# Five of sixteen transposed-probability copies on VectorE in the last three slots of a two-layer decoder

## The chip, the cores and the metric

One Trainium2 chip, eight cores, one launch. All cores run the same program on their own inputs. The time of a run is the device time of the slowest core, in microseconds. A profile shows one execution on the slowest core (core 3 here), as a span from its first to its last instruction.

## What is computed

The reference is a two-layer decoder over x of shape (8, 256, 128), one batch element per core. Layer 0 adds a minimal-LSTM scan, a cross-attention and a mixture of experts; layer 1 adds a gated linear attention, an mLSTM block and a second mixture of experts. The part that the change touches is the cross-attention of layer 0, with 16 heads of 8 channels:

```python
scores = jnp.einsum('bhqd,bhkd->bhqk', q, k)
distance_bias = -jnp.log(distances + 1e-09) * jnp.abs(distance_scaling)
scores = scores + distance_bias[:, None, :, :]
attn = jax.nn.softmax(scores, axis=-1)
out = jnp.einsum('bhqk,bhkd->bhqd', attn, v)
...
keep = rank < capacity
```

The rank of a token within an expert counts the tokens of all batch elements, so every core needs the routing of all eight. Each core therefore runs the layer-0 attention for all eight batch elements, its own first.

## The kernel before

The eight batch elements are eight **slots** (SLOTS). Each slot has 16 **units** (UNITS): two query tiles of 128 rows times eight pairs of heads; units are numbered 0 to 127 through the kernel. A unit goes through five steps on three engines:

- TensorE computes the two score matrices of 128x256 into one of two score banks (`scores`, L897);
- VectorE adds the distance bias to each half and takes its minimum (L1393, two instructions with a small read-out each);
- ScalarE exponentiates the two halves into `prob` (L693);
- TensorE transposes the four 128x128 blocks into one of two TURN banks (`turn_probs`, L916);
- ScalarE or VectorE copies that bank, 128x512, to `pT` in SBUF (`turned_copy`, L680 on ScalarE, L1376 on VectorE). For two units together TensorE then multiplies by the values (`weigh`, L938).

The function `copied_by_act` decides who copies a unit. Before the change VectorE copies units 0 and 1 of each slot and ScalarE the fourteen others.

The five engines run their own programs in order. Those orders come from generators, one per activity, which are merged by due times in units of a slot (`together`, `course`, `unit_at`); within one generator the order is fixed. In step u of the attention, TensorE's generator does `scores(u + 2)`, then, when u is odd, `weigh` for units u-5 and u-4, then `turn_probs(u - 2)`. VectorE's does the two bias instructions of unit u and then, if VectorE is the one that copies it, the copy of unit u-3. ScalarE's does the two exponentials of u and then the copy of u-3. Other activities (the scan of a later slot, L1289 to L1303; projections; the outcome of the slot before, L971; layer 0's experts, L1020, L729, L1518, L1001) come in between.

Waits tie the steps. `scores(u)` waits until VectorE has done the bias of unit u-2, as the two share a bank:

```python
if unit >= 2:
    pe.wait_ge(s_biased.sem, unit - 1)
```

`turn_probs(u)` waits for the exponentials of u and for the copy of u-2; `weigh` waits for the copies of both its units. A copy of u waits for the transposes of u, on whichever engine it stands:

```python
dve.wait_ge(p_turned.sem, unit + 1)
if unit >= PT_RING:
    dve.wait_ge(pv_done.sem, (unit - PT_RING) // 2 + 1)
nc.vector.tensor_copy(pT[:, unit % PT_RING], bank[TURN + unit % 2][:]).then_inc(pT_dve.sem, 1)
```

Each of an expert's up-projections (L1020) is squashed by ScalarE (L729) and multiplied by VectorE (L1518), and its down-projection (L1001) waits for VectorE's second product.

Of the kernel before, what the change touches and what calls it, by code (L numbers as in the profile page):

```python
# [37 lines left out]
UNITS = NT * (H // 2)  # L38
# [13 lines left out]

TURN_LAG, COPY_LAG, WEIGH_LAG = 2, 3, 4

ACT_COPIES = (2, 3, 4, 5, 6, 7, 8, 9, 10, 11, 12, 13, 14, 15)


HV = HD + 1
# [18 lines left out]


def copied_by_act(unit):
    return unit % UNITS in ACT_COPIES  # L80


def together(*lanes):
# [25 lines left out]
def decoder(nc, a, out):  # L109
    with ExitStack() as ctx:  # L110
# [3 lines left out]
        def sig(name, per):  # L114
            return Signal(nc, ctx, name, per)
# [199 lines left out]
        s_biased = sig("s_biased", UNITS)  # L315
        p_ready = sig("p_ready", UNITS)
        p_turned = sig("p_turned", UNITS)
        pT_dve = sig("pT_dve", UNITS - len(ACT_COPIES))
        pT_act = sig("pT_act", len(ACT_COPIES))
        pv_done = sig("pv_done", QUADS)  # L320
        value_ready = sig("value_ready", 1)
        heads_psum = sig("heads_psum", 1)
# [64 lines left out]
        def unit_at(unit):  # L387
            return unit / UNITS
# [239 lines left out]
        def _(act):  # L628
# [46 lines left out]
            def attention():  # L675
                def turned_copy(unit):
                    act.wait_ge(p_turned.sem, unit + 1)
                    if unit >= PT_RING:
                        act.wait_ge(pv_done.sem, (unit - PT_RING) // 2 + 1)
                    nc.scalar.copy(pT[:, unit % PT_RING], bank[TURN + unit % 2][:]).then_inc(pT_act.sem, 1)  # L680

                for unit in range(ALL_UNITS):
                    yield unit_at(unit)
                    k, u = divmod(unit, UNITS)
                    qt, hp = divmod(u, H // 2)
                    act.wait_ge(s_biased.sem, unit + 1)
                    if unit >= PROB_RING:
                        act.wait_ge(p_turned.sem, unit - PROB_RING + 1)
                    for j in range(2):
                        if j == 1:  # L690
                            yield unit_at(unit + 0.57)
                        col = qt * H + 2 * hp + j
                        last = nc.scalar.activation(prob[:, unit % PROB_RING, j], sc[:, unit % SC_RING, j], ACT.Exp, scale=-1.0,  # L693
                                                    bias=mneg[:, k % 2, col:col + 1])
                    last.then_inc(p_ready.sem, 1)
                    yield unit_at(unit + 0.58)
                    if unit >= COPY_LAG and copied_by_act(unit - COPY_LAG):
                        turned_copy(unit - COPY_LAG)
                for unit in range(ALL_UNITS, ALL_UNITS + COPY_LAG):
                    yield unit_at(unit + 0.37)  # L700
                    if copied_by_act(unit - COPY_LAG):
                        turned_copy(unit - COPY_LAG)
# [96 lines left out]
        def _(pe):  # L799
            def tok(n):  # L800
                return slice(n * P, (n + 1) * P)

            def half(n):
                return slice(n * S, (n + 1) * S)
# [82 lines left out]
            def attention():  # L887
                def scores(unit):
                    k, u = divmod(unit, UNITS)
                    qt, hp = divmod(u, H // 2)  # L890
                    if u == 0:
                        pe.wait_ge(qr_in.sem, qr_in.at(k, qr_in.per))
                    if unit >= 2:
                        pe.wait_ge(s_biased.sem, unit - 1)
                    for j in range(2):
                        h = 2 * hp + j
                        last = nc.tensor.matmul(bank[SCORE + unit % 2][:, half(j)], qr[:, k % 2, h, tok(qt)], kr[:, k % 2, h, :],  # L897
                                                start=True, stop=True)
                    last.then_inc(s_psum.sem, 1)

                def wait_copied(unit):

                    k, u = divmod(unit, UNITS)
                    by_act = sum(copied_by_act(n) for n in range(u + 1))
                    if copied_by_act(unit):
                        pe.wait_ge(pT_act.sem, pT_act.at(k, by_act))
                    else:
                        pe.wait_ge(pT_dve.sem, pT_dve.at(k, u + 1 - by_act))

                def turn_probs(unit):  # L910
                    pe.wait_ge(p_ready.sem, unit + 1)
                    if unit >= 2:
                        wait_copied(unit - 2)
                    for j in range(2):
                        for kt in range(NT):
                            last = nc.tensor.transpose(bank[TURN + unit % 2][:, tok(NT * j + kt)], prob[:, unit % PROB_RING, j, tok(kt)], ident[:])  # L916
                    last.then_inc(p_turned.sem, 1)

                def weigh(quad):

                    k, q = divmod(quad, QUADS)
                    qt, t = divmod(q, H // 4)
                    if q == 0:
                        pe.wait_ge(v_ready.sem, v_ready.at(k, 1))
                        if k >= 1:

                            pe.wait_ge(value_ready.sem, k)
                    wait_copied(2 * quad)
                    wait_copied(2 * quad + 1)
                    for kt in range(NT):  # L930
                        for h in range(4 * t, 4 * t + 4):
                            r, g, m = SPOT[h]
                            unit, j = 2 * quad + (h % 4) // 2, h % 2
                            first = kt == 0 and h == FIRST_IN_GROUP[g]
                            left = (h + 1) * GROUP - m * HV
                            window = v_pad[:, k % V_RING, kt].rearrange("p h c -> p (h c)")[:, left:left + GROUP]
                            to = r * S + qt * P
                            last = nc.tensor.matmul(bank[VALUE][g * GROUP:(g + 1) * GROUP, to:to + P], window,  # L938
                                                    pT[:, unit % PT_RING, tok(NT * j + kt)], start=first, stop=kt == NT - 1,
                                                    tile_position=(0, g * GROUP), skip_group_check=True)  # L940
                    last.then_inc(pv_done.sem, 1)

                yield unit_at(-1)
                scores(0)
                scores(1)
                for unit in range(ALL_UNITS + WEIGH_LAG):
                    yield unit_at(unit)
                    if unit + 2 < ALL_UNITS:
                        scores(unit + 2)
                    yield unit_at(unit + 0.38)  # L950
                    if WEIGH_LAG < unit and (unit - WEIGH_LAG) % 2 == 1:
                        weigh((unit - WEIGH_LAG) // 2)
                    yield unit_at(unit + 0.19)
                    if TURN_LAG <= unit < ALL_UNITS + TURN_LAG:
                        turn_probs(unit - TURN_LAG)
# [826 lines left out]
```

## Time and profile before

| what | value |
|---|---|
| median of 3 runs | 352.73 us (352.0 to 352.75) |
| the profiled execution's own time | 351.78 us |
| its span on core 3, the slowest | 350.0 us (the eight cores: 347.8 to 350.0) |
| TensorE matmul busy | 316.4 us, 90% of the span |
| VectorE busy | 238.1 us, 68% |
| ScalarE busy | 241.8 us, 69% |
| GpSimd busy | 69.6 us, 20% |
| chain that ended last | TensorE 63%, VectorE 13%, ScalarE 9% |

The span is what the profile covers; the execution's own time is 1.78 us longer. Matmuls are pipelined and their ends are modelled, so the time from one matmul's start to the next one's is the better measure of TensorE's pace. An average over the span mixes stages: the attention of slots 0 to 7 fills the time from about 44 to 262 us, and after it come the rest of layer 0's experts and layer 1.

### The profile page before, as it was taken

The page shows a single profiled execution, that of the slowest core. Times are in us where ns is not written, and L with a number is a line of the kernel's source. Part 1 is how long each engine was busy: PE and PEld are TensorE (multiplying, and loading weights), DVE is VectorE, ACT ScalarE, POOL GpSimd, SP SyncE. Part 2 cuts the span into 40 slices and gives each one's busy share as a digit, 9 for nine tenths or more (in the row PEclk, how much of TensorE's full clock was granted, in tenths as well). Part 3 has the DMA queues.
Part 4 walks back from the last instruction along what each step waited for, and adds up shares of the span by engine and source line. Part 5 has one row for each costly group of instructions (what it writes and reads, how often), then busy time and mean ns, then how long its engine had stood idle before and what let it go on. Part 6 is the DMA issues. An engine that isn't in the chain of part 4 may idle for free.

```text
span 350.0 us, 8391 instructions; the slowest of 8 cores (347.8 to 350.0 us)
## 1 busy us (share of the span) xinstructions
PE 316.4 (90%) x2823; PEld 255.3 (73%) x2823; DVE 238.1 (68%) x974; ACT 241.8 (69%) x559; POOL 69.6 (20%) x94
## 2 busy tenths in 40 slices
PE   5955498999999999999999999999988998898996
PEld 3643375787677877877877877788857786687996
DVE  4165568969989979988978987677638584454212
ACT  1583059999999899999989989987972214305451
POOL 4141232232350241213214113000000130120000
PEclk9698769999999999999999999999999999769999
DMA  6803705926717505705303404934040000000000
GB/s 168 286 1 90 164 3 147 276 79 158 191 51 159 142 12 131 188 21 129 70 1 104 96 1 114 239 90 120 0 122 3 0 0 2 0 0 2 2 2 15
DMA packets 26115, 29.57 MB, mean 84 GB/s; under 512 B 2764, under 2 KB 21460, under 8 KB 24792
## 3 DMA queue, kind: packets, MB, share of 16 engines
q1 hardware_dynamic: 26072, 29.03, 32.8%
q8 instruction: 23, 0.38, 0.5%
q14 instruction: 20, 0.16, 0.2%
HBM read 24.70 MB, written 4.33 MB: 83 GB/s over the span
## 4 chain that ended last, share of the span: by engine, by line
PE 63%; DVE 13%; ACT 9%; issue 7%; DMA 4%; POOL 1%; SPq 1%; DVEq 0%; ACTq 0%; POOLq 0%
PE bank L916 12%; PE bank L1001 8%; PE bank L938 8%; PE bank L836 6%; PE bank L897 5%; PE bank L810 5%; ACT prob L693 4%; PE bank L1185 4%; PE bank L1020 3%; DMA kr<-bounce_k 2%; PE bank L845 2%; PE bank L815 2%; DVE mix L1393 2%; DVE mix L1289 2%; DVE mix L1295 1%
## 5 line engine op out<-in xcount | busy, mean ns | idle before, releaser
L693 ACT ACTIVATE prob<-mix,mneg 128x256 f32<-128x256 f32 x256 | 120.4, 512 | 7.0 <-DVE mneg L1393 6.9
L1393 DVE CUSTOM_DVE_ANT_0 mix<-bank,nb 128x256 f32<-128x256 f32 x256 | 97.2, 418 | 20.4 <-PE bank L897 14.7
L916 PE MATMUL bank<-rnn_pack,prob 128*128 128x128 f32 x512 | 80.7, 280 | 0.1
L680 ACT COPY pT<-bank 128x512 f32<-128x512 f32 x112 | 65.2, 582 | 4.9 <-PE bank L916 4.4
L916 PEld LDWEIGHTS bank<-rnn_pack,prob 128*128 128x128 f32 x512 | 57.0, 141 | 14.7 <-issue 12.0
L897 PE MATMUL bank<-kr,qr 72*128 72x256 bf16 x256 | 49.6, 276 | 2.2 <-DMA kr<-bounce_k 2.0
L938 PE MATMUL bank<-pT,v_pad 128*32 128x128 f32 x1024 | 41.2, 278 | 3.1 <-ACT pT L680 3.0
L938 PEld LDWEIGHTS bank<-pT,v_pad 128*32 128x32 f32 x1024 | 24.3, 109 | 18.7 <-issue 10.6
L810 PE MATMUL bank<-idle_zeros 128*128 128x256 f32 x122 | 32.7, 424 | 2.2 <-POOL phalf L517 1.3
L836 PE MATMUL bank<-n_rnn_xnT,rnn_pack 128*128 128x256 f32 x96 | 31.5, 439 | 2.2 <-ACT mix L649 1.2
L897 PEld LDWEIGHTS bank<-kr,qr 72*128 72x128 bf16 x256 | 25.0, 100 | 8.9 <-DMA kr<-bounce_k 2.2
L1001 PE MATMUL bank<-w_down,hid 128*128 128x128 f32 x256 | 31.1, 275 | 0.0
L1001 PEld LDWEIGHTS bank<-w_down,hid 128*128 128x128 f32 x256 | 30.2, 192 | 0.4
L810 PEld LDWEIGHTS bank<-idle_zeros 128*128 128x128 f32 x122 | 25.8, 217 | 6.5 <-POOL phalf L517 1.3
L649 ACT ACTIVATE mix<-bank,b_rnn_half 128x256 f32<-128x256 f32 x48 | 21.0, 478 | 8.5 <-PE bank L836 8.1
L836 PEld LDWEIGHTS bank<-n_rnn_xnT,rnn_pack 128*128 128x128 f32 x96 | 18.3, 221 | 5.9 <-ACT mix L649 2.6
L792 ACT ACTIVATE hid<-bank,later_pack 128x256 f32<-128x256 f32 x32 | 13.1, 476 | 11.8 <-PE bank L1185 11.7
L1393 DVE DVE_READ_ACCUMULATOR2_ANT mneg<- 128x1 f32 x256 | 21.1, 83 | 0.0
L1675 DVE SCALAR_TENSOR_TENSOR x_e<-bank,gate,x_e 128x128 f32<-128x128 f32 x16 | 5.0, 347 | 20.1 <-PE bank L1001 20.1
L635 ACT COPY n_rnn_xnT<-bank 128x256 f32<-128x256 f32 x10 | 3.8, 380 | 20.1 <-PE bank L815 20.0
L563 POOL TENSOR_TENSOR mix<-mix,qk_p 128x512 f32<-128x512 f32 x7 | 8.1, 1161 | 47.5 <-DVE qk_p L1341 47.5
L845 PE MATMUL bank<-rnn_pack,mix 128*128 128x128 f32 x64 | 9.9, 303 | 8.1 <-DVE mix L1300 8.1
(254 smaller groups left out, 460.2 us busy)
## 6 DMA issues: line engine op xcount, KB each, us to landing
qr<-bounce_q SPq DMA_DIRECT2D x24, 192.0 KB
kr<-bounce_k SPq DMA_DIRECT2D x24, 192.0 KB
w_up<-in_w_up SPq DMA_DIRECT2D x8, 512.0 KB, 8.3
w_down<-in_w_down SPq DMA_DIRECT2D x8, 512.0 KB, 10.0
nb<-in_dist SPq DMA_DIRECT2D x8, 256.0 KB, 6.9
bounce_q<-qk_p SPq DMA_DIRECT2D x8, 192.0 KB, 2.4
bounce_k<-qk_p SPq DMA_DIRECT2D x8, 192.0 KB, 2.5
later_pack<-in_later_pack SPq DMA_DIRECT2D x1, 1028.5 KB
```

The source lines that it names most:

```text
L649: last = nc.scalar.activation(dst[:, e], gate_bank(k, g)[:, e * S:(e + 1) * S], ACT.Tanh, bias=b_rnn_half[:, g * EH + e:g * EH + e + 1], s ...
L680: nc.scalar.copy(pT[:, unit % PT_RING], bank[TURN + unit % 2][:]).then_inc(pT_act.sem, 1)
L693: last = nc.scalar.activation(prob[:, unit % PROB_RING, j], sc[:, unit % SC_RING, j], ACT.Exp, scale=-1.0, bias=mneg[:, k % 2, col:col + 1])
L810: nc.tensor.matmul(bank[idle][:, 0:S], idle_zeros[:, 0:P], idle_zeros[:], start=True, stop=True)
L836: last = nc.tensor.matmul(gate_bank(k, g)[:, half(e)], w_rnn[:, c * P:(c + 1) * P], n_rnn.xnT[:], start=True, stop=True)
L845: last = nc.tensor.matmul(bank[RNN][:, tok(n)], hT[:, e, tok(n)], wd_rnn[:, e], start=(e == 0), stop=(e == EH - 1))
L897: last = nc.tensor.matmul(bank[SCORE + unit % 2][:, half(j)], qr[:, k % 2, h, tok(qt)], kr[:, k % 2, h, :], start=True, stop=True)
L916: last = nc.tensor.transpose(bank[TURN + unit % 2][:, tok(NT * j + kt)], prob[:, unit % PROB_RING, j, tok(kt)], ident[:])
L938: last = nc.tensor.matmul(bank[VALUE][g * GROUP:(g + 1) * GROUP, to:to + P], window, pT[:, unit % PT_RING, tok(NT * j + kt)], start=first, ...
L1001: last = nc.tensor.matmul(to[:, tok(n)], hid[:, e % HID_RING, c, tok(n)], w_down[:, e, c], start=(c == 0), stop=(c == FC - 1))
L1185: last = nc.tensor.matmul(bank[2 * (e % 2) + c2][:, half(c)], w_up[:, e, f:f + P], n_moe.xnT[:], start=True, stop=True)
L1393: last = nc.vector.tensor_tensor_reduce(sc[:, unit % SC_RING, j], bank[SCORE + unit % 2][:, j * S:(j + 1) * S], nb[:, k, qt], 1.0, BIG, AL ...
```

## The change

In slots 5, 6 and 7, VectorE also copies units 5, 9 and 13 of the slot: nine copies in all leave ScalarE's program and enter VectorE's (units 85, 89, 93, 101, 105, 109, 117, 121 and 125). TensorE waits for the same copies as before, on counts made anew. Nothing else changes; from here on the changed file's line numbers are four or five higher.

```diff
-ACT_COPIES = (2, 3, 4, 5, 6, 7, 8, 9, 10, 11, 12, 13, 14, 15)
+DVE_COPIES = ((0, 1),) * 5 + ((0, 1, 5, 9, 13),) * 3
...
 def copied_by_act(unit):
-    return unit % UNITS in ACT_COPIES
+    return unit % UNITS not in DVE_COPIES[unit // UNITS]
+
+
+def copies_by_act(units):
+
+    return sum(copied_by_act(n) for n in range(units))
...
-        pT_dve = sig("pT_dve", UNITS - len(ACT_COPIES))
-        pT_act = sig("pT_act", len(ACT_COPIES))
+        pT_dve = sig("pT_dve", 1)
+        pT_act = sig("pT_act", 1)
...
                 def wait_copied(unit):
 
-                    k, u = divmod(unit, UNITS)
-                    by_act = sum(copied_by_act(n) for n in range(u + 1))
+                    by_act = copies_by_act(unit + 1)
                     if copied_by_act(unit):
-                        pe.wait_ge(pT_act.sem, pT_act.at(k, by_act))
+                        pe.wait_ge(pT_act.sem, by_act)
                     else:
-                        pe.wait_ge(pT_dve.sem, pT_dve.at(k, u + 1 - by_act))
+                        pe.wait_ge(pT_dve.sem, unit + 1 - by_act)
```

VectorE's program at the end of slot 5, before: the second half of unit 96's bias, three routing steps and the first half of unit 97's bias (each half is an ISA row and its read-out; `mix` is the scratch that holds the biased scores, `bank` a PSUM bank, `nb` the distance bias, `mneg` the row's minimum).

```order
L1393 ISA mix,mneg<-bank,nb 128x256
L1393 ISA mneg 128x1
L1415 TENSOR_TENSOR cmp_gt<-cmp_gt,cmp_eq 128x128
L1418 TENSOR_REDUCE cnt<-cmp_gt 128x16
L1459 TENSOR_SCALAR sel_other<-cnt,att_pack 128x16
L1393 ISA mix,mneg<-bank,nb 128x256
L1393 ISA mneg 128x1
```

The same place now:

```order
L1397 ISA mix,mneg<-bank,nb 128x256
L1397 ISA mneg 128x1
L1419 TENSOR_TENSOR cmp_gt<-cmp_gt,cmp_eq 128x128
L1422 TENSOR_REDUCE cnt<-cmp_gt 128x16
L1463 TENSOR_SCALAR sel_other<-cnt,att_pack 128x16
L1380 COPY pT<-bank 128x512
L1397 ISA mix,mneg<-bank,nb 128x256
L1397 ISA mneg 128x1
```

The copy of unit 93 stands ahead of the bias of unit 97, for whose end TensorE's `scores(99)` waits.

VectorE's program late in slot 6, before: the routing steps, the two halves of unit 113's bias, and the product for an expert.

```order
L1418 TENSOR_REDUCE cnt<-cmp_gt 128x16
L1459 TENSOR_SCALAR sel_other<-cnt,att_pack 128x16
L1393 ISA mix,mneg<-bank,nb 128x256
L1393 ISA mneg 128x1
L1393 ISA mix,mneg<-bank,nb 128x256
L1393 ISA mneg 128x1
L1518 SCALAR_TENSOR_TENSOR hid<-hid,bank 128x512
```

The same place now:

```order
L1422 TENSOR_REDUCE cnt<-cmp_gt 128x16
L1463 TENSOR_SCALAR sel_other<-cnt,att_pack 128x16
L1380 COPY pT<-bank 128x512
L1397 ISA mix,mneg<-bank,nb 128x256
L1397 ISA mneg 128x1
L1397 ISA mix,mneg<-bank,nb 128x256
L1397 ISA mneg 128x1
L1522 SCALAR_TENSOR_TENSOR hid<-hid,bank 128x512
```

The copy of unit 109 stands ahead of the bias of unit 113 and of the expert's product `hid`. On ScalarE the matching copies are gone from behind the exponentials of the third unit after; the programs of TensorE, GpSimd and SyncE keep their order.

## Rows read from the trace of the kernel before

**Rows 1.** Windows by stretch: us, busy us of PE, PEld, DVE, ACT, POOL, PEclk, DMA share, GB/s.

```profile
212.40:239.20 26.80, 26.33 (x290) 21.36 (x291) 19.61 (x85) 24.59 (x57) 0.64 (x3) 1.00 0.68 173
...
239.20:262.00 22.80, 21.23 (x258) 16.73 (x256) 12.17 (x55) 18.95 (x43) 0.22 (x1) 1.00 0.19 55
...
300.00:304.00 4.00, 2.61 (x13) 2.15 (x12) 2.44 (x6) 2.70 (x9) 1.64 (x4) 0.73 0.00 0
```

**Rows 2.** Tile pT from 180 to 265 us: the copies, and TensorE's waits for them.

```profile
L680 ACT COPY pT<-bank x45: 560/586/620, 180.3 to 259.8; 128x512 f32<-128x512 f32 x45
...
L1376 DVE COPY pT<-bank x6: 691/692/692, 183.9 to 238.1; 128x512 f32<-128x512 f32 x6
...
  PE bank L938: 2.3, 4
```

**Rows 3.** Timeline of slot 0, unit 1: start us, us, engine, line, what.

```profile
51.76 0.60 PE L916 MATMUL bank<-rnn_pack,prob 128*128 128x128 f32 x4
...
52.39 0.69 DVE L1376 COPY pT<-bank 128x512 f32<-128x512 f32 x1 [0.27 <-PE bank L916]
...
53.00 0.41 DVE L1393 CUSTOM_DVE_ANT_0 mix<-bank,nb 128x256 f32<-128x256 f32 x1
...
53.82 0.11 PEld L897 LDWEIGHTS bank<-kr,qr 72*128 72x128 bf16 x2 [0.28 <-DVE mneg L1393]
```

**Rows 4.** Timeline of PE, slot 6, unit 101: transposes, next scores but one, next weighing.

```profile
217.45 0.66 PE L916 MATMUL bank<-rnn_pack,prob 128*128 128x128 f32 x4
...
218.60 0.38 PE L897 MATMUL bank<-kr,qr 72*128 72x256 bf16 x2
...
219.45 0.64 PE L938 MATMUL bank<-pT,v_pad 128*32 128x128 f32 x16 [0.47 <-ACT pT L680]
```

**Rows 5.** Timeline of PE, slot 5, unit 93: the same three.

```profile
206.95 0.65 PE L916 MATMUL bank<-rnn_pack,prob 128*128 128x128 f32 x4
...
208.10 0.39 PE L897 MATMUL bank<-kr,qr 72*128 72x256 bf16 x2
...
210.93 0.64 PE L938 MATMUL bank<-pT,v_pad 128*32 128x128 f32 x16 [0.40 <-ACT pT L680]
```

**Rows 6.** Timelines of PE and DVE, slot 5, unit 85: transposes, the scan, scores.

```profile
192.29 0.66 PE L916 MATMUL bank<-rnn_pack,prob 128*128 128x128 f32 x4
...
192.41 1.27 DVE L1300 TENSOR_TENSOR_SCAN mix<-mix 128x256 f32<-128x256 f32 x2
...
194.80 0.38 PE L897 MATMUL bank<-kr,qr 72*128 72x256 bf16 x2
```

**Rows 7.** Timelines of PE and DVE, slot 6, unit 109: transposes, expert product, down-projection.

```profile
230.69 0.66 PE L916 MATMUL bank<-rnn_pack,prob 128*128 128x128 f32 x4
...
231.10 0.68 DVE L1518 SCALAR_TENSOR_TENSOR hid<-hid,bank 128x512 f32<-128x512 f32 x1
...
232.07 1.95 PE L1001 MATMUL bank<-w_down,hid 128*128 128x128 f32 x16
```

**Rows 8.** Timelines of PE and ACT, slot 7, units 117 and 121.

```profile
245.87 0.66 PE L916 MATMUL bank<-rnn_pack,prob 128*128 128x128 f32 x4
...
247.37 0.52 ACT L693 ACTIVATE prob<-mix,mneg 128x256 f32<-128x256 f32 x1
...
248.66 0.60 ACT L680 COPY pT<-bank 128x512 f32<-128x512 f32 x1
...
249.49 0.60 PE L916 MATMUL bank<-rnn_pack,prob 128*128 128x128 f32 x4
...
252.60 0.66 PE L916 MATMUL bank<-rnn_pack,prob 128*128 128x128 f32 x4
```

**Rows 9.** Timeline of PE: a down-projection behind the scores of unit 110.

```profile
224.25 1.95 PE L1001 MATMUL bank<-w_down,hid 128*128 128x128 f32 x16
```

**Rows 10.** Timelines of SP and PE: slot 7's last key transfer issued, its scores begin.

```profile
217.19 0.42 SPq L466 DMA_DIRECT2D kr<-bounce_k  x1
...
228.28 0.38 PE L897 MATMUL bank<-kr,qr 72*128 72x256 bf16 x2
```

## The prediction

> **What bounds the kernel now.** I read the windows first, cut at the ends of the slots that the change touches. From 212.40 to 239.20 us TensorE is busy for 26.33 of 26.80 us and ScalarE for 24.59; from 239.20 to 262.00 TensorE for 21.23 of 22.80, ScalarE for 18.95, VectorE for only 12.17 [rows 1]. So TensorE sets the pace, ScalarE is close behind, and VectorE looks idle enough for more copies. Next I read the tile that the change is about: from 180 to 265 us TensorE stood for 2.3 us, in four waits, until ScalarE had copied pT [rows 2]. That is what the change can win back at most, if nothing else is lost.
>
> What VectorE's idle share doesn't show is where in its program the copy stands, so I read the timeline of slot 0, where VectorE copies unit 1 with nothing in between. The transposes start at 51.76. VectorE stood for 0.27 us until they were done and began the copy at 52.39, 0.63 after their start. The bias of unit 5, queued behind the copy, began at 53.00, 0.61 later. TensorE's scores of unit 7 wait for that bias and began at 53.82, after an idle 0.28 us that ended on VectorE [rows 3]. From transposes to those scores: 2.06 us; from the copy's start: 1.43.
>
> Without such a copy TensorE is quicker. In slot 6 the transposes of unit 101 start at 217.45 and the scores of unit 107, the same two steps later, at 218.60: 1.15 us [rows 4]. So a copy on VectorE holds TensorE for 2.06 - 1.15 = 0.91 us wherever only the next scores and transposes lie between. The mechanism is the order of a queue: VectorE has run ahead, the copy makes it stand until TensorE has transposed, and the next bias, which could have been done long before, comes after. The two score banks leave TensorE just that much lead.
>
> **The change part by part.** Each moved copy takes 0.586 us off ScalarE and puts 0.691 us on VectorE [rows 2]; nine make 5.3 us less and 6.2 us more, off the path by themselves. TensorE's program and its waits for copies keep their order, and so do GpSimd's and SyncE's; the new counts cost nothing, as each wait remains one wait. What counts is each copy's place. The scores that are held up are those of unit n+6 for a copy of unit n.
>
> - Unit 85: the copy stands behind the scan, which ends at 192.41 + 1.27 = 193.68, when the transposes are long done; plus 1.43 the scores could start at 195.11, against 194.80 before [rows 6]: **0.3 us**.
> - Units 89 and 105: a down-projection of 1.95 us lies between transposes and held scores (one of the two is in [rows 9]). That covers 0.91: **0**. Without it each would cost 0.9.
> - Unit 93: transposes at 206.95, scores 1.15 later at 208.10 [rows 5]: **0.9 us**. The weighing at 210.93 stood for 0.40 until ScalarE's copy; this doesn't take up the loss, since ScalarE's next exponentials wait for the same bias and it comes late with the rest.
> - Unit 101: 0.91 on the scores; but the weighing behind them waited for 0.47 until ScalarE had copied this very unit [rows 4], and that wait goes: **0.4 us**.
> - Unit 109: behind the copy stand the two halves of unit 113's bias and then an expert's product, for which the down-projection waits. Copy from 230.69 + 0.63 = 231.32, bias done 1.43 later at 232.75 at the latest, product of 0.68 until 233.43; TensorE wanted it at 232.07 [rows 7]. From 0.91 (the scores alone) to 1.36; I take **1.3 us**, nearer the product, which is last in its queue.
> - Unit 117: an up-projection lies between, which all but covers the held scores; but ScalarE's exponentials of unit 121 can start only at 245.87 + 2.06 = 247.93, not 247.37. Then the copy of 118 starts 0.56 after 248.66 and ends at 249.8, and the transposes that wait for it were at 249.49 [rows 8]: **0.3 us**.
> - Unit 121: transposes at 252.60 [rows 8], nothing but one pair between: **0.9 us**. ScalarE's chain to the slot's end moves with it.
> - Unit 125: last copy but two, VectorE in place of ScalarE at 0.691 for 0.586: **0.1 us**.
>
> Sum: 0.3 + 0.9 + 0.4 + 1.3 + 0.3 + 0.9 + 0.1 = **4.2 us**. The projection of slot 7's queries and keys also stands behind unit 93's copy, some 2 us later. Its last transfer is issued at 217.19 and slot 7's scores begin at 228.28 [rows 10], 11 us later: covered. If not, it would cost those 2 us at most.
>
> The profiled execution took 351.78 us, 0.95 below the median. Added to the first the sum gives 356.0, to the median **356.9 us**, which I forecast.
>
> Both ends: a later wait for ScalarE could swallow part after all. The 0.40 behind unit 93 leaves 0.5 of it, of 2.3 us of waits some 1.4 lie at the end of slot 7 and could swallow the 0.9 and 0.1 there, unit 117's 0.3 may vanish and unit 109 cost the scores alone: 0.3 + 0.5 + 0.4 + 0.9 = 2.1, or 354.8. At the other end each of the seven places without cover costs a full 0.91, unit 109 1.36: 6 x 0.91 + 1.36 = 6.8, or 359.5.
>
> A rule to weigh is one on TensorE's clock. In the last slot TensorE is idle for 1.57 of 22.80 us and the granted clock is 1.00, the 2.4 GHz level, throughout [rows 1]; so more waits of about this size leave it there, and I add nothing. The Trainium skill, "TensorE: Matmul & The Clock Gate", section "A second HAM failure mode: psum-queue depth-cycling", says that small idle gaps between groups of matmuls that cycle through PSUM banks made the gate swing between its levels; by that rule the sum would be that of the last rival below, 6.4 us, where by the row it stays at 4.2. This trace does not show the rule at work at such gaps.
>
> **The rivals.**
>
> *ScalarE's relief wins* (faster). ScalarE is busy for 24.59 of 26.80 us, and TensorE waits for its copies four times [rows 1, 2]. If the nine copies free it and VectorE takes them in its idle time, up to 2.3 us go: 350.4 us, 351.6 with half. It decides at one point: the bias behind the copy must be done within 1.15 us of the transposes' start, or at least 0.91 us of other matmuls must lie between. Slot 0 measures 2.06 [rows 3], and only two of nine places have the cover. Chance 0.10.
>
> *Loss and relief cancel*: 352.0 to 353.4, as all waits for ScalarE go and the stalls are half of what I add. Chance 0.05.
>
> *Small loss*: a later wait swallows most stalls, 0.7 to 2.1 us remain: 353.4 to 354.8. Chance 0.07.
>
> *The clock falls too*: from 300 to 304 us TensorE worked for 2.61 of 4.00 us and the granted clock averaged 0.73 [rows 1], a loss of 1.1 us of clock. Were that to happen once in each of slots 6 and 7, 2.2 us come on top: 359.1. Against it stands the clock of 1.00 above. This is where the skill's rule would lead. Chance 0.04.
>
> That the change does not do what it says is excluded: the copies stand in VectorE's program where the text of the change shows them.
>
> **How the numbers follow.** The forecast case, 354.8 to 359.5, has 0.74. A measurement of this kernel can tell about 0.2% (0.7 us) from no change. Faster: 0.10 (the first rival); same: 0.05; slower: 0.74 + 0.07 + 0.04 = 0.85. The range takes in the small loss, my case and the falling clock, 353.4 to 359.5, with 0.85; some of it I expect to leak past my bounds.
>
> **What would show each step.** TensorE's work is unchanged; its idle time in front of the scores (L897's new line), put down to VectorE's read-out of the bias, should appear after units 93, 101, 109 and 121, about 0.9 us each, and not after 89 and 105. VectorE's copies at the new places should start 0.03 us after the transposes' recorded end, as in slot 0 (51.76 + 0.60, then 52.39 [rows 3]), with VectorE idle before. The down-projection behind unit 109 should wait for the product of VectorE. The three stretches of slots 5 to 7 together should be about 4 us longer, and those before and after as they were. I am wrong if VectorE comes to the copies after the transposes are done, if the scores do not wait there, or if TensorE's waits for ScalarE shrink by more than the new ones add.

## The result, and the profile after

The changed kernel takes 357.76 us (median of 4 runs) against 352.51 us (4 runs) for the kernel before: a ratio of 1.0142, with a 95% interval of 1.0121 to 1.0163, so 4.3 to 5.7 us slower. One of the four runs of the changed kernel, of 370.22 us, fell in a slow state and is left out of the ratio. The forecast was 356.9 us in a range of 353.4 to 359.5.

The first thing to read is how little the totals say. These are groups of the page of the changed kernel (line, engine, operation, tiles, count, then busy us, mean ns, and idle us in front with what ended it):

```profile
PE 318.2 (89%) x2823; PEld 255.2 (72%) x2823; DVE 243.2 (68%) x983; ACT 238.0 (67%) x550; POOL 69.9 (20%) x94
...
L698 ACT ACTIVATE prob<-mix,mneg 128x256 f32<-128x256 f32 x256 | 120.3, 512 | 16.4 <-DVE mneg L1397 15.8
...
L685 ACT COPY pT<-bank 128x512 f32<-128x512 f32 x103 | 59.8, 581 | 4.9 <-PE bank L920 4.6
L902 PE MATMUL bank<-kr,qr 72*128 72x256 bf16 x256 | 50.0, 279 | 6.7 <-DVE mneg L1397 3.4
...
L1380 DVE COPY pT<-bank 128x512 f32<-128x512 f32 x25 | 17.2, 689 | 16.0 <-PE bank L920 16.0
```

The same two groups, scores and VectorE's copies, in the kernel before:

```profile
L897 PE MATMUL bank<-kr,qr 72*128 72x256 bf16 x256 | 49.6, 276 | 2.2 <-DMA kr<-bounce_k 2.0
...
L1376 DVE COPY pT<-bank 128x512 f32<-128x512 f32 x16 | 11.0, 690 | 7.3 <-PE bank L916 7.3
```

VectorE is busy for the same 68% as before, and ScalarE's share has fallen from 69% to 67%. TensorE was idle for 6.7 us in front of the scores (L902), 3.4 of them until VectorE's read-out of the bias; before, it was 2.2, 2.0 of them for a transfer. VectorE's 25 copies cost 17.2 us of work and 16.0 us of standing still until TensorE had transposed, where 16 copies stood for 7.3. That standing costs nothing by itself, as VectorE has time to spare; what it costs depends on what is queued behind the copy.

Next, where the time lies. I took the start of every pair's weighing in TensorE's timeline, after the change (core 5, now the slowest) and before (core 3), and subtracted. Up to the weighing of units 82 and 83 the difference between the two cores is a constant 1.23 us, and from there on it grows. These are the increases by place (us). The row of a unit takes in the weighing of its own pair and those behind it, up to but not including the pair of the next row. The other columns are the experiments below, worked out in the same way, and other cores of after and of three of the experiments give the same within 0.02 at each place:

```
unit   after   e1     e2     e3     e4     e5     e6     e7     e8     e9    e10    e11
 85     0.21   0.58   0.00   0.22   0.00   0.00   0.84   0.00  -0.01   0.00  -0.01  -0.01
 89     0.00   0.00   0.00  -0.01  -0.01   0.00   0.00  -0.01   0.00   0.00   0.00   0.01
 93     0.94  -0.29   0.01   0.01  -0.35   0.00   0.01  -0.28  -0.29  -0.30  -0.29   0.01
101     0.44   0.39  -0.01   0.00  -0.54   0.00  -0.14  -0.55  -0.54  -0.54  -0.53   0.01
105    -0.10  -0.16  -0.01  -0.01  -0.02  -0.01   0.20  -0.02  -0.01  -0.01   0.00   0.01
109     1.52   0.00   0.01   0.51   0.00   1.52   0.80   0.01   0.00   0.00   0.01   0.00
117     0.52   0.01   0.00   0.01   0.01   0.00   0.73   0.00   0.00   0.01   0.00   0.52
121     0.92  -0.36  -0.01   0.00  -0.43   0.00  -0.01   0.01   0.21   0.00  -0.35   0.01
125     0.10   0.10   0.00  -0.01  -0.07  -0.01   0.00   0.09   0.09  -0.01   0.05  -0.01
sum     4.55   0.27  -0.01   0.72  -1.41   1.50   2.43  -0.75  -0.55  -0.85  -1.12   0.55
```

The 4.55 us of this trace are also the difference between the medians of the eight cores' spans (349.3 before, 353.85 after), and they lie inside the interval of the times. Now the places. Unit 93, timelines of TensorE and VectorE (start, us, engine, line, what, idle in front), to hold against [rows 5]:

```profile
208.39 0.66 PE L920 MATMUL bank<-rnn_pack,prob 128*128 128x128 f32 x4
...
209.09 0.69 DVE L1380 COPY pT<-bank 128x512 f32<-128x512 f32 x1 [1.72 <-PE bank L920]
209.69 0.41 DVE L1397 CUSTOM_DVE_ANT_0 mix<-bank,nb 128x256 f32<-128x256 f32 x1
...
210.38 0.08 DVE L1397 DVE_READ_ACCUMULATOR2_ANT mneg<- 128x1 f32 x1
...
210.52 0.39 PE L902 MATMUL bank<-kr,qr 72*128 72x256 bf16 x2 [0.81 <-DVE mneg L1397]
...
213.31 0.65 PE L942 MATMUL bank<-pT,v_pad 128*32 128x128 f32 x16 [0.36 <-ACT pT L685]
```

VectorE had nothing to do for 1.72 us and stood in front of the copy. In the kernel before it did the bias of the same unit, 97, ahead of TensorE's transposes (206.95 there):

```profile
205.88 0.42 DVE L1393 CUSTOM_DVE_ANT_0 mix<-bank,nb 128x256 f32<-128x256 f32 x1
```

From transposes to held scores it is now 210.52 - 208.39 = 2.13 us, against 1.15 before. The last row is the wait for ScalarE that might have swallowed the loss: 0.40 before, 0.36 now, so it came late with the rest.

Unit 109, the dearest place, to hold against [rows 7]:

```profile
233.41 0.66 PE L920 MATMUL bank<-rnn_pack,prob 128*128 128x128 f32 x4
...
234.11 0.69 DVE L1380 COPY pT<-bank 128x512 f32<-128x512 f32 x1 [0.97 <-PE bank L920]
...
235.40 0.68 DVE L1522 SCALAR_TENSOR_TENSOR hid<-hid,bank 128x512 f32<-128x512 f32 x1
...
235.54 0.39 PE L902 MATMUL bank<-kr,qr 72*128 72x256 bf16 x2 [0.81 <-DVE mneg L1397]
236.23 2.02 PE L1005 MATMUL bank<-w_down,hid 128*128 128x128 f32 x16 [0.30 <-DVE hid L1522]
```

One late copy shows up as two waits: 0.81 us for the bias, and behind it 0.30 for the product that was third in the queue.

Unit 117, where the loss reaches TensorE by way of ScalarE, to hold against [rows 8]; a second fence has the held scores behind unit 121:

```profile
252.21 0.51 ACT L698 ACTIVATE prob<-mix,mneg 128x256 f32<-128x256 f32 x1 [0.96 <-DVE mneg L1397]
...
253.50 0.57 ACT L685 COPY pT<-bank 128x512 f32<-128x512 f32 x1
...
254.22 0.63 PE L920 MATMUL bank<-rnn_pack,prob 128*128 128x128 f32 x4 [0.21 <-ACT pT L685]
```

```profile
258.05 0.69 DVE L1380 COPY pT<-bank 128x512 f32<-128x512 f32 x1 [2.23 <-PE bank L920]
...
259.48 0.39 PE L902 MATMUL bank<-kr,qr 72*128 72x256 bf16 x2 [0.81 <-DVE mneg L1397]
```

And the relief that was hoped for: the tile pT from 183 to 270 us, to hold against [rows 2].

```profile
L685 ACT COPY pT<-bank x35: 562/573/596, 182.9 to 265.6; 128x512 f32<-128x512 f32 x35
L1380 DVE COPY pT<-bank x15: 661/691/692, 185.1 to 263.5; 128x512 f32<-128x512 f32 x15
...
  PE bank L942: 2.0, 4
```

Nine copies left ScalarE, and TensorE's weighings still stand for 2.0 us in four waits (2.3 before). The wait of 0.47 behind unit 101 is gone, and a new one has come, for VectorE's own copy of unit 125:

```profile
263.53 0.69 DVE L1380 COPY pT<-bank 128x512 f32<-128x512 f32 x1 [1.91 <-PE bank L920]
...
264.37 0.64 PE L942 MATMUL bank<-pT,v_pad 128*32 128x128 f32 x16 [0.20 <-DVE pT L1380]
```

The windows of slots 6 and 7, cut at the same work as [rows 1] (there 26.80 and 22.80 us long):

```profile
214.78:243.44 28.66, 26.74 (x290) 21.22 (x291) 21.33 (x88) 23.40 (x54) 1.19 (x3) 1.00 0.63 171
243.44:267.78 24.34, 21.66 (x258) 16.57 (x256) 13.95 (x58) 17.50 (x40) 0.22 (x1) 1.00 0.16 45
```

The same 290 and 258 matmuls, 1.86 and 1.54 us more time, and the granted clock still 1.00.

### The profile page after: what moved, and what is told of

It is laid out like the page before. It is cut to its first block, busy times and chain, and to the rows that moved or that the text cites. A ratio compares the mean times of both kernels' runs of the same rounds, so it can differ in the third digit from the quotient of the medians.

```text
span 356.0 us, 8391 instructions; the slowest of 8 cores (352.1 to 356.0 us)
## 1 busy us (share of the span) xinstructions
PE 318.2 (89%) x2823; PEld 255.2 (72%) x2823; DVE 243.2 (68%) x983; ACT 238.0 (67%) x550; POOL 69.9 (20%) x94
## 4 chain that ended last, share of the span: by engine, by line
PE 65%; DVE 11%; ACT 10%; issue 7%; DMA 5%; SPq 1%; POOL 1%; DVEq 0%; ACTq 0%; POOLq 0%
PE bank L920 12%; PE bank L1005 8%; PE bank L942 8%; PE bank L841 6%; PE bank L902 6%; PE bank L815 5%; PE bank L1189 4%; ACT prob L698 3%; PE bank L1024 3%; DMA kr<-bounce_k 2%; DVE mix L1397 2%; DMA rnn_pack<-in_rnn_pack 2%; PE bank L820 2%; PE bank L975 1%; ACT nb L662 1%
## 5 line engine op out<-in xcount | busy, mean ns | idle before, releaser
L685 ACT COPY pT<-bank 128x512 f32<-128x512 f32 x103 | 59.8, 581 | 4.9 <-PE bank L920 4.6
L902 PE MATMUL bank<-kr,qr 72*128 72x256 bf16 x256 | 50.0, 279 | 6.7 <-DVE mneg L1397 3.4
L902 PEld LDWEIGHTS bank<-kr,qr 72*128 72x128 bf16 x256 | 24.6, 101 | 14.9 <-DVE mneg L1397 5.3
L1380 DVE COPY pT<-bank 128x512 f32<-128x512 f32 x25 | 17.2, 689 | 16.0 <-PE bank L920 16.0
```

## The experiments

The theory: a copy that stands in VectorE's queue ahead of a bias costs what the bias comes late by, less what TensorE can do meanwhile, place by place. The rivals: VectorE's load itself; a loss that doesn't add up by places; and, for the missing gain, that ScalarE's relief is worth much and is only masked.

All edits are against the changed kernel. The kernel before is measured beside each group of experiments, on three chips: 352.12 us for e1 to e4, 352.20 for e5 to e8, 353.46 for e9 to e11.

**e1: each copy one bias later.** VectorE has then done the bias that TensorE needs before it comes to the copy.

```diff
+LATE_COPIES = (85, 89, 93, 101, 105, 109, 117, 121, 125)
...
-                    if unit >= COPY_LAG and not copied_by_act(unit - COPY_LAG):
-                        turned_copy(unit - COPY_LAG)
+                    for n in (unit - COPY_LAG - 1, unit - COPY_LAG):
+                        if n >= 0 and not copied_by_act(n) and n + COPY_LAG + (n in LATE_COPIES) == unit:
+                            turned_copy(n)
```

> The same nine copies on VectorE, each one bias later in its program: the copy of unit n stands behind the bias of unit n+4, where the change has it ahead. Queue theory (the loss comes from the bias of n+4 standing behind a copy that waits for the transposes): the stalls of 0.8 us at the scores after units 93, 101, 109 and 121 go, and so does the wait of the down-projection for the expert's product after unit 109; what is left is ScalarE's relief. The waits for ScalarE's copies behind 93, 101 and 121 (0.40, 0.47 and 0.65 us before) should mostly go: 351.0 to 352.0 us, 0.5 to 1.5 below the kernel before. Rival (nine copies are simply too much for VectorE, or its copies are too slow, 0.69 against 0.58 us): the time stays near the changed kernel's, 356 to 358 us.

Measured: 351.95 us against 352.12, ratio 0.9995 (0.998 to 1.0011). The same nine copies on the same engine, and the whole loss is gone. But the expected gain of 0.5 to 1.5 us did not come either, and the trace says why. Timelines of this run at units 85 (first row) and 101:

```profile
195.65 0.65 PE L943 MATMUL bank<-pT,v_pad 128*32 128x128 f32 x16 [0.52 <-DVE pT L1381]
...
218.66 0.69 DVE L1525 SCALAR_TENSOR_TENSOR hid<-hid,bank 128x512 f32<-128x512 f32 x1 [1.31 <-ACT hid L735]
219.26 0.68 DVE L1381 COPY pT<-bank 128x512 f32<-128x512 f32 x1
...
220.09 0.65 PE L943 MATMUL bank<-pT,v_pad 128*32 128x128 f32 x16 [0.86 <-DVE pT L1381]
```

At unit 101 the later copy fell behind an expert's product, for which VectorE stood 1.31 us until ScalarE had squashed; now the weighing waits for the copy. So 0.29, 0.16 and 0.36 us were won at 93, 105 and 121, and 0.58, 0.39 and 0.10 lost at 85, 101 and 125: 0.27 on the whole.

**e2: only the two covered places**, units 89 and 105, at the change's own place in the queue.

```diff
-DVE_COPIES = ((0, 1),) * 5 + ((0, 1, 5, 9, 13),) * 3
+DVE_COPIES = ((0, 1),) * 5 + ((0, 1, 9), (0, 1, 9), (0, 1))
```

> Only the two copies that have a down-projection between the transposes and the scores held up: units 89 and 105 on VectorE, the seven others back on ScalarE. Queue theory: no stall, 352.3 to 352.8 us, within 0.2 us of the kernel before (the wait of 0.13 us for the copy of unit 104 may go). Rival (each moved copy costs alike, 5.2 us over nine): 2 x 0.58 = 1.2 us slower, 353.7 us.

Measured: 352.06 us against 352.12, ratio 0.9999 (0.998 to 1.0018), and no shift at any place. The down-projection covers them.

**e3: the load without the wait.** ScalarE keeps its copies; at the nine places VectorE does an addition of 128x512 on top, into a tile that nobody reads.

```diff
-DVE_COPIES = ((0, 1),) * 5 + ((0, 1, 5, 9, 13),) * 3
+DVE_COPIES = ((0, 1),) * 8
+EXTRA = (85, 89, 93, 101, 105, 109, 117, 121, 125)
...
+                    if unit - COPY_LAG in EXTRA:
+                        nc.vector.tensor_tensor(spare[:], nb[:, unit // UNITS], nb[:, unit // UNITS], ALU.add)
```

> All copies stay as in the kernel before; VectorE does nine additions of 128x512 in SBUF, with no wait and to a tile that nobody reads, at the places where the change puts its copies. They are work on top of the reference's. Queue theory: VectorE's extra time of 0.5 to 0.7 us at each place is hidden, as VectorE runs ahead; only the place after unit 85, where VectorE has no lead behind the scan, and the expert's product after 109 may cost up to 0.3 us each: 352.5 to 353.2 us. Rival (VectorE's load is the cause): like the change, 356 to 358 us.

Measured: 353.3 us against 352.12, ratio 1.003 (1.0011 to 1.0049), a little above the expectation; the trace has 0.72 us of it, 0.22 at unit 85, where VectorE is busy with the scan, and 0.51 at unit 109. Timelines of DVE and PE there:

```profile
231.17 0.68 DVE L1404 TENSOR_TENSOR spare<-nb 128x512 f32<-128x512 f32 x1
...
232.46 0.68 DVE L1528 SCALAR_TENSOR_TENSOR hid<-hid,bank 128x512 f32<-128x512 f32 x1
...
233.28 2.02 PE L1007 MATMUL bank<-w_down,hid 128*128 128x128 f32 x16 [0.28 <-DVE hid L1528]
```

The addition is as long as a copy, and at the other seven places it costs nothing. The difference between an addition and a copy there is that the copy waits for TensorE. At unit 85 the addition costs what the copy costs (0.22 against 0.21): there it is VectorE's work behind the scan that is paid for, not a wait, and at unit 109 the work is 0.51 of the 1.52.

**e4: relief alone.** The nine copies are left out altogether, on both engines, and so are TensorE's waits for them; the weighing of these units reads what an earlier unit left.

```diff
-DVE_COPIES = ((0, 1),) * 5 + ((0, 1, 5, 9, 13),) * 3
+DVE_COPIES = ((0, 1),) * 8
+LEFT_OUT = (85, 89, 93, 101, 105, 109, 117, 121, 125)
...
-    return unit % UNITS not in DVE_COPIES[unit // UNITS]
+    return unit not in LEFT_OUT and unit % UNITS not in DVE_COPIES[unit // UNITS]
```

> The nine copies are left out altogether: neither ScalarE nor VectorE copies these units, and the weighing of them reads what an earlier unit left in the buffer. It shows what ScalarE's relief alone is worth. Queue theory: TensorE's waits for ScalarE of 0.40, 0.47 and 0.65 us go in the main, 1.0 to 1.6 us: 351.0 to 351.7 us; the last wait of the slot, for unit 127, stays. Rival (ScalarE is the bound in these slots, so nine copies of 0.47 us from issue to issue come off the path): 4.2 us, 348.3 us.

Measured: 350.84 us against 352.12, ratio 0.996 (0.9938 to 0.9982); 1.41 us by the trace, nearly all at units 93, 101 and 121. That is the ceiling of what these nine places can bring, whoever copies, as long as the other copies stay with ScalarE: the waits for ScalarE that stay belong to those.

**e5: unit 109 alone**, as in the change.

```diff
+DVE_COPIES = ((0, 1),) * 6 + ((0, 1, 13), (0, 1))
```

> Of the nine copies only the one of unit 109 moves, at the change's place: ahead of the bias of unit 113 and of the expert's product. Queue theory, from the step of the changed kernel's trace there: the scores of unit 115 stall 0.8 us, the down-projection 0.3 more on VectorE's product, together 1.4 to 1.6 us behind unit 109 and nothing elsewhere: 353.5 to 353.8 us against 352.1. Rival (the loss grows with the number of copies, evenly): 5.2 / 9 = 0.6 us, 352.7.

Measured: 354.47 us against 352.20, ratio 1.006 (1.0039 to 1.0082); 1.52 us at this place, as in the whole change, nothing anywhere else. The time lies 0.7 us above the expected range; the interval of the ratio (1.4 to 2.9 us) takes in the expected 1.4 to 1.6. This place costs the same with and without the other eight.

**e6: the units before them**, 4, 8 and 12 of each slot.

```diff
+DVE_COPIES = ((0, 1),) * 5 + ((0, 1, 4, 8, 12),) * 3
```

> As many copies as in the change, but of units 4, 8 and 12 of slots 5 to 7 in place of 5, 9 and 13. For an even unit the weighing of two units, 0.57 us, lies between its transposes and the scores held up, so 1.72 us of room in place of 1.15 against the 2.06 that the copy and bias take, and the first expert's up-projections cover more of them. Queue theory: no stall of 0.8 us; 0.2 to 0.3 us at units 104 and 116, where only the weighing lies between; about 0.9 us at unit 84, whose copy stands ahead of slot 7's scan; some 0.4 us won behind units 92 and 100 by ScalarE's relief: 352.3 to 353.6 us. Rival (nine more copies on VectorE cost the same wherever they stand): 357 us.

Measured: 354.39 us against 352.20, ratio 1.0065 (1.004 to 1.0089): 0.8 us above the expected range. (In the table its units stand in the rows of the next odd ones.) The cost behind unit 84 was expected (0.9, and it is 0.84). What I had missed is that the queue has another reader than the scores at units 108 and 116: they cost 0.80 us where nothing was expected, and 0.73 in place of 0.2 to 0.3. Timelines of this run at units 84, 108 and 116:

```profile
196.40 1.13 PE L850 MATMUL bank<-rnn_pack,mix 128*128 128x128 f32 x8 [1.08 <-DVE mix L1304]
...
235.42 2.02 PE L1005 MATMUL bank<-w_down,hid 128*128 128x128 f32 x16 [0.30 <-DVE hid L1522]
...
248.60 0.69 DVE L1380 COPY pT<-bank 128x512 f32<-128x512 f32 x1 [3.05 <-PE bank L920]
249.21 0.41 DVE L1397 CUSTOM_DVE_ANT_0 mix<-bank,nb 128x256 f32<-128x256 f32 x1
...
249.90 0.68 DVE L1522 SCALAR_TENSOR_TENSOR hid<-hid,bank 128x512 f32<-128x512 f32 x1
...
250.63 1.13 PE L1024 MATMUL bank<-n_moe_xnT,w_up 128*128 128x256 f32 x4 [0.21 <-DVE hid L1522]
```

At 84 the copy stands ahead of the scan, at 108 and 116 ahead of an expert's product, and these are what TensorE waits for at the end. Of the 0.4 us expected from ScalarE's relief, 0.14 came (row 101).

**e11: unit 117 alone**, run with e9 and e10, for a term of the sum that was 0.2 us off.

```diff
+DVE_COPIES = ((0, 1),) * 5 + ((0, 1), (0, 1), (0, 1, 5))
```

> Only unit 117 is copied by VectorE in addition, at the place that the change gives it. If its cost is its own, weighings from 118/119 on come 0.5 us later, as in the changed kernel (predicted 0.3): 352.6 to 352.9 with a kernel before of 352.2. Rival: the 0.5 came there from the copies of 113 to 121 together, and alone it costs 0.3 or less, as predicted.

Measured: 353.61 us against 353.46, ratio 0.9993 (0.9971 to 1.0015), which can't tell 0.3 from 0.5 (-1.0 to +0.5 us). The trace can: 0.11 at its first weighing and 0.41 at the next, 0.52 in all, as in the change. The cost is the place's own.

**e7 to e10: only the places that give something.** e4 and e1 name them: 93, 101 (by a late copy of 100, which stands ahead of the product) and the end of slot 7.

```diff
+DVE_COPIES = ((0, 1),) * 5 + ((0, 1, 13), (0, 1, 4), (0, 1, 10))
+LATE_COPIES = (93, 100, 122)
```

> Three copies only, each placed by the traces so that it relieves ScalarE ahead of one of TensorE's waits and holds up nothing: units 93, 100 and 122, each behind the bias of the fourth unit after. The waits of 0.40, 0.47 and 0.65 us behind units 93, 101 and 121 should shrink by 0.36, 0.5 and 0.43, as they did where the copies were left out: 1.2 to 1.4 us faster than the kernel before, 350.7 to 350.9 us, as fast as with nine copies left out. If VectorE's copy of unit 100 holds up a bias that TensorE waits for, 0.4 us less.

e8 adds unit 121 to it:

> The same with unit 121 as well, behind the bias of unit 125: ScalarE has one copy less in its chain to the end of slot 7. If ScalarE's chain sets the end of the slot, the wait behind units 122 and 123 (0.65 us before) goes wholly: up to 0.2 us faster than the version with three; if the scores set it by then, 0.06 us slower, as behind unit 121 in the late version.

Measured: e7 351.4 us against 352.20, ratio 0.9979 (0.9965 to 0.9993); e8 351.6, 0.9985 (0.9968 to 1.0001). Both miss their expectation, which was 1.2 to 1.4 us for e7 and from 0.06 less to 0.2 more than that for e8; by the trace they win 0.75 and 0.55, and e8's interval takes in no change. 93 and 100 gave 0.28 and 0.55, near the expected 0.36 and 0.5; 122 gave nothing at its place and cost 0.09 behind it, and with 121 beside it the place lost 0.21. So the gains at the end of slot 7 do not simply add up. In e7's timeline of TensorE (core 4) the wait behind unit 121 has only changed its name:

```profile
254.05 0.63 PE L921 MATMUL bank<-rnn_pack,prob 128*128 128x128 f32 x4 [0.74 <-DVE pT L1381]
```

So e9 leaves 122 on ScalarE, `LATE_COPIES = (93, 100)`:

> Of the nine and the three, only units 93 and 100 are copied by VectorE, each one bias later than in the change. Additive theory: the run with three late copies had shifts of +0.06 and -0.42 at unit 93 and -0.54 at unit 100, and +0.10 behind unit 122; without 122 the sum is -0.9, so 0.9 us faster than the kernel before, 351.2 to 351.5. Rival: the steps depend on one another, and ScalarE's chain at the slot's end needs 122 on VectorE to keep the gain: 0.5 us faster or less.

and e10 takes 121 instead, `DVE_COPIES = ((0, 1),) * 5 + ((0, 1, 13), (0, 1, 4), (0, 1, 9))` with `LATE_COPIES = (93, 100, 121)`:

> Units 93, 100 and 121 on VectorE, each one bias later. By the run in which all nine stood late, unit 121 gives +0.06 and then -0.42, and nothing at the tail's 0.10 if the copy of 122 is not on VectorE: sum -0.9 - 0.36 = -1.3, so 350.8 to 351.2. Rival: the gain at 121 in that run came from 117 or 125 being on VectorE too (they took ScalarE's work there), and 121 alone gives nothing: as with two copies, 351.2 to 351.5.

Measured, on a chip on which the kernel before took 353.46 us: e9 352.02, ratio 0.9956 (0.9937 to 0.9974); e10 351.49, ratio 0.9933 (0.9906 to 0.9959). Both absolute times miss their expectation upward, with the kernel before 1.3 us higher than beside the other experiments. By the trace e9 wins 0.85 us and e10 1.12, with 0.35 from unit 121, which its rival had at nothing. The ratios give more (1.4 us at the least for e10). So does e11's, measured beside them: 0.25 us faster by the ratio, 0.55 slower by the trace. All three lie 0.7 to 1.3 us to the same side, so the likelier source is what they share, the time of the kernel before on that chip; this is not shown. The tile pT of e10, 180 to 264 us, shows the relief that the change was without:

```profile
L1381 DVE COPY pT<-bank x9: 686/692/693, 184.4 to 253.0; 128x512 f32<-128x512 f32 x9
...
  PE bank L943: 1.2, 2
  PE bank L921: 0.3, 1
```

Two waits of the weighings are left of four, with three copies moved in place of nine. e10 is faster than the kernel before by its interval, and so faster than the changed one.

## Why the prediction was right, and where its sum was off

**The mechanism** held at every place it was claimed for. VectorE reached the copies early and stood (1.72, 0.97 and 2.23 us in the rows above), the held scores stood 0.81 us each after 93, 101, 109 and 121, and nothing was lost at 89 and 105. e1 takes the order away and leaves the load: the loss goes. e3 leaves the load and takes the wait away: 0.72 us of 4.55 stay, at units 85 and 109. What I did not vary is the number of score banks; that two of them set TensorE's lead is argued from the program alone.

**The terms.** The sum was 4.2 us and the trace has 4.55.

- Units 93 and 121: 0.9 predicted, 0.98 and 0.97 at the scores. The price came from slot 0, where the transposes took 0.60 us [rows 3]; here they take 0.66, so that 2.06 becomes 2.13 (unit 93 above).
- Unit 101: 0.4 predicted, 0.44. Scores late by the full stall, the wait for ScalarE [rows 4] gone.
- Unit 85: 0.3 predicted, 0.21; unit 125: 0.1 and 0.10; unit 105: 0, and 0.10 won.
- Unit 109: **1.3 predicted, 1.52.** The product began where the sum put it (235.40 less the 2.72 by which this core is late until then is 232.68; predicted 232.75 at the latest). It ended at 236.08, and the down-projection began at 236.23. I had let the reader start the moment the writer ends; the 0.15 us between them was missing. That makes 236.23 - 2.72 - 232.07 = 1.44, and the down-projection itself took 2.02 us, not 1.95. The choice of 1.3, where the sum gave 1.36, took off another 0.06.
- Unit 117: **0.3 predicted, 0.52.** The same omission: the copy of 118 ended at 254.07, on the time scale of the kernel before 254.07 - 4.24 = 249.83, as forecast (249.8), and the transposes began 0.15 later, at 254.22. The up-projection did not cover the held scores whole either: 0.11 leaked through (e11), of which the prediction made nothing. But that is no second term: it lies within the 0.52, as the end of ScalarE's copy set when the transposes began.

The two terms that were off, 0.22 each, outweigh the others. The 4.2 was too small mainly by what it takes to hand over, twice; 0.09 and 0.10 too much at units 85 and 105 made up for part of it by luck.

**The rivals.** ScalarE's relief was put at up to 2.3 us from [rows 2]. e4 measures it: 1.41, even if nobody copies. So it could not have paid for the stalls, and in the change only a fraction was seen (the wait behind 101). Loss and relief did not cancel, since the relief is at three places only (e4's column) and the loss at six and a little at a seventh. A later wait that swallows the loss did not come: the one behind unit 93 stayed at 0.36.

The clock did not fall: 1.00, the 2.4 GHz level, in both windows above, with TensorE standing 1.92 and 2.68 us in them. The Trainium skill, "TensorE: Matmul & The Clock Gate", section "A second HAM failure mode: psum-queue depth-cycling", tells of a bf16 kernel in which small idle gaps between groups of matmuls that cycle through PSUM banks made the clock gate swing. This trace, with four gaps of 0.81 us in front of the scores and a granted clock of 1.00, does not show that here.

## What to carry to other kernels

Before moving work to an idle engine, look up what stands behind the new place in that engine's program. An instruction that has to wait makes what stands behind it late, however idle the engine is (VectorE was busy for 68% here, and the scores after unit 93 came 0.98 us later), and the price is the lateness of the first thing that another engine needs, less what that engine can do meanwhile. Put it one producer later if its own reader can wait, look at what it then falls behind (here another product, and the gain was gone), and move only the pieces that someone was seen waiting for.

## What was not expected

That one bias of delay turns 5 us slower into no change (e1), that three chosen copies do more than nine (by the traces e10 wins 1.12 us and e1 loses 0.27), and that 0.15 us lie between an engine's recorded end and the start of its reader on TensorE, at units 109 and 117. The wait for VectorE's copy of unit 125 shows the same (264.22 to 264.37), but behind the short read-out of a bias it is 0.06 (210.46 to 210.52, unit 93). The trace of the kernel before had it already: at unit 101 ScalarE's copy ended at 219.31 and the weighing of [rows 4] began at 219.45, so it could have been in the sum.

```profile
218.72 0.59 ACT L680 COPY pT<-bank 128x512 f32<-128x512 f32 x1
```
